# Pre-norm attention and ternary FFN on eight cores: order of the front, projection order with a lead of one tile, and the last tile's scalars

## What was changed

The halo rows of x are loaded first, into 16 partitions next to each other, and no longer over a cleared buffer. The first column block of V's weights comes in quarters between the tiles of x. ScalarE applies the normalisation of tiles 0, 5 and 7, and loads its table ahead of them; the clearing of Vt goes from VectorE to GpSimd. TensorE runs the first eight tiles of V in quarters of four matmuls in a written order. In the tail LEAD goes from 3 to 1, with three half tiles and the rest of tile 0 ahead; the projection's tiles follow whole, the transposes come behind a tile's first group, and three buffers hold the projection's result in place of four. For the last tile ScalarE makes the reciprocal root from the last block's squares, and the centring is shared by both engines.

```diff
-LEAD = 3
+ACT_APPLIES = (0, 5, 7)
+LEAD = 1
...
-    ymid = place("ymid", D, F32, at_f)
-    junk = place("junk", D, BF16, at_wp + 57344)
+    ymid = place("ymid", D, F32, at_f + 49152)
+    junk = place("junk", D, BF16, at_f + 65536)
     xre = place("xre", D, F32, at_f + 16384)
-    abuf = place("abuf", 4 * D, F32, at_f + 24576)
+    abuf = place("abuf", 3 * D, F32, at_f + 24576)
...
-    lead = [("p", t_, ng) for ng in range(4) for t_ in range(LEAD)]
-    rest = [("p", t_, ng) for t_ in range(LEAD, NT) for ng in range(4)]
+    lead = [("p", t_, ng) for t_, ng in ((0, 0), (0, 1), (1, 0), (1, 1), (2, 0), (2, 1), (0, 2), (0, 3))]
+    rest = [("p", t_, ng) for t_ in range(LEAD, NT) for ng in range(4) if ("p", t_, ng) not in lead]
...
-        j = s - 2 if s < FFN0 else s - 3
-        return j if job(j) and s != FFN0 else None
+        return s - 3 if job(s - 3) else None
...
         def _(q):
+            q.dma_start(out=xhalo[0:8, :], in_=x_hbm[0:8, :]).then_inc(x_in[0], 16)
+            q.dma_start(out=xhalo[8:16, :], in_=x_hbm[OWN + HALO:OWN + 2 * HALO, :]).then_inc(x_in[0], 16)
             q.dma_start(out=ident[:], in_=ident_in).then_inc(ident_in_sem, 16)
-            q.wait_ge(halo_zero, 1)
-            q.dma_start(out=xhalo[0:8, :], in_=x_hbm[0:8, :]).then_inc(x_in[0], 16)
-            q.dma_start(out=xhalo[64:72, :], in_=x_hbm[OWN + HALO:OWN + 2 * HALO, :]).then_inc(x_in[0], 16)
-            q.wait_ge(applied, 9)
+            q.wait_ge(*x_applied(7))
+            q.wait_ge(*x_applied(8))
...
             load_x(1)
-            load_v(0, 0, 0, HALFW)
             load_x(2)
-            load_v(1, 0, HALFW, FULLW)
-            for u in range(3, 9):
-                load_x(u)
-            load_v(2, 1, 0, FULLW)
+            load_x(3)
+            load_quarter(0)
+            load_x(4)
+            load_quarter(1)
+            load_x(5)
+            load_quarter(2)
+            g_.memset(Vt[:], 0.0).then_inc(vt_clear, 1)
+            load_x(6)
+            load_quarter(3)
+            load_x(7)
+            load_x(8)
+            load_v(1)
...
+            g_.wait_ge(vt_made, 56)
...
-                t.wait_ge(applied, u + 1)
+                t.wait_ge(*x_applied(u))
+                rows = x_rows(u)
...
-                        last = t.transpose(tpx[half][:, k8 * 128:(k8 + 1) * 128],
-                                           ls(u)[:, kc * 128:(kc + 1) * 128], ident[:])
+                        last = t.transpose(tpx[half][:, k8 * 128:k8 * 128 + rows],
+                                           ls(u)[0:rows, kc * 128:(kc + 1) * 128], ident[0:rows, 0:rows])
...
+            def v_part(n, i):
+
+                v_tile(n, 4 * i, 4 * i + 4)
...
                 if k0 == 0:
-                    if vt == 0:
-                        t.wait_ge(vw_in[0 if ng == 0 else ng + 1], 16)
+                    if vt == 0 and ng:
+                        t.wait_ge(vw_in[ng - 1], 16)
                     t.wait_ge(tx_v, min(vt + 1, 8) + 1)
                     t.wait_ge(tx_s, min(vt + 1, 8) + 1)
                     v_bank_free(n)
-                elif n == 0:
-                    t.wait_ge(vw_in[1], 16)
+                if n == 0:
+                    t.wait_ge(vq_in[k0 // 4], 16)
                 for kc in range(k0, k1):
                     last = t.matmul(vbanks[n % 4][:], lnT[:, kc * TOK + 128 * vt:kc * TOK + 128 * vt + 128],
                                     vwbf[:, (ng % 2) * FULLW + kc * NB:(ng % 2) * FULLW + (kc + 1) * NB],
...
             x_transposes(0)
             x_transposes(1)
-            for n in range(len(V_ITEMS)):
+            x_transposes(2)
+            v_part(0, 0)
+            x_transposes(3)
+            v_part(1, 0)
+            v_part(0, 1)
+            v_part(1, 1)
+            v_part(2, 0)
+            v_part(2, 1)
+            x_transposes(4)
+            v_part(0, 2)
+            v_part(1, 2)
+            v_part(2, 2)
+            v_part(3, 0)
+            v_part(3, 1)
+            x_transposes(5)
+            v_part(3, 2)
+            v_part(0, 3)
+            v_part(1, 3)
+            v_part(2, 3)
+            x_transposes(6)
+            v_part(3, 3)
+            v_tile(4, 0, 16)
+            v_part(5, 0)
+            v_part(5, 1)
+            x_transposes(7)
+            v_part(5, 2)
+            v_part(5, 3)
+            v_part(6, 0)
+            x_transposes(8)
+            v_part(6, 1)
+            v_part(6, 2)
+            v_part(7, 0)
+            v_part(6, 3)
+            v_part(7, 1)
+            v_part(7, 2)
+            v_part(7, 3)
+            for n in range(8, len(V_ITEMS)):
                 if V_ITEMS[n][1] == 8:
                     v_halos(n)
-                    continue
-                v_tile(n, 0, 8)
-                if n + 2 <= 8:
-                    x_transposes(n + 2)
-                v_tile(n, 8, 16)
+                else:
+                    v_tile(n, 0, 16)
 
             t.wait_ge(padded, 4)
-            t.wait_ge(vt_made, 56)
             for G in range(STEPS + LAG_T):
                 g, h = G - LAG_S, G - LAG_T
 
...
-            for i in range(4, 4 * LEAD):
+            for i in range(4, len(lead)):
...
-                    tail_mm(gidx[(stage, t_, ng)], 0, 16)
+                    if gidx[(stage, t_, ng)] >= len(lead):
+                        tail_mm(gidx[(stage, t_, ng)], 0, 16)
                     j = turned(s_)
-                    if ng == (2 if s_ < FFN0 else 0) and j is not None:
+                    if ng == 0 and j is not None:
...
-            s.wait_ge(consts, 2)
-            for u in range(9):
+            def x_rstd(u):
                 rstd(mvc(u, 2), mvc(u, 1), u + 1, var_ready, epsv).then_inc(rstd_ready, 1)
-                if u:
-                    x_copy(u - 1)
-                if u in (5, 7):
-                    v_copy(u - 4)
+
+            def x_apply(u):
+                rows = x_rows(u)
+                s.wait_ge(var_ready, u + 1)
+                s.wait_ge(s_own.sem, s_own.on(s.activation(mvc(u, 2)[0:rows], mvc(u, 1)[0:rows], AF.Ln,
+                                                          bias=epsv[0:rows, :])))
+                s.wait_ge(s_own.sem, s_own.on(s.activation(mvc(u, 2)[0:rows], mvc(u, 2)[0:rows], AF.Exp, scale=-0.5)))
+                s.wait_ge(s_own.sem, s_own.on(s.activation(mvc(u, 3)[0:rows], mvc(u, 0)[0:rows], AF.Identity,
+                                                          scale=mvc(u, 2)[0:rows])))
+                if u >= 2:
+                    s.wait_ge(half_tx, 2 * (u - 2) + 2)
+                s.activation(ls(u)[0:rows, :], xs(u), AF.Identity, scale=mvc(u, 2)[0:rows],
+                             bias=mvc(u, 3)[0:rows]).then_inc(applied_s, 1)
+
+            s.wait_ge(consts, 3)
+            s.activation(warm[:], warm[:], AF.Exp)
+            x_apply(0)
+            x_copy(0)
+            x_rstd(1)
+            x_rstd(2)
+            x_copy(1)
+            x_rstd(3)
+            x_copy(2)
+            x_copy(3)
+            x_rstd(4)
+            x_copy(4)
+            x_apply(5)
+            x_copy(5)
+            x_rstd(6)
+            v_copy(1)
+            x_copy(6)
+            v_copy(3)
+            x_apply(7)
+            x_rstd(8)
+            x_copy(7)
+            v_copy(5)
             x_copy(8)
-            for n in range(5, len(V_ITEMS)):
+            v_copy(7)
+            for n in range(8, len(V_ITEMS)):
                 if n % 2 or V_ITEMS[n][1] == 8:
                     v_copy(n)
 
...
+                    if j:
                         s.wait_ge(y_sq, j)
-                    s.activation(squares(s_, j), at(j), AF.Square, accum_out=sc(j, 4)).then_inc(a_sq, 1)
+                    s.activation(junk[:], at(j), AF.Square, accum_out=sc(j, 4)).then_inc(a_sq, 1)
...
                 if u == NT - 2:
                     s.wait_ge(f_sq, NT - 1)
                     for ng in range(4):
+                        if ng == 3:
+                            s.wait_ge(y_in[(NT - 1) % 2], 16 * ((NT - 1) // 2 + 1))
+                            s.activation(yt(NT - 1), yt(NT - 1), AF.Identity, bias=sc(NT - 1, 8), scale=-1.0
+                                         ).then_inc(last_y, 1)
                         s.wait_ge(last_made, ng + 1)
                         s.activation(block(junk, ng), block(ft(NT - 1), ng), AF.Square,
                                      accum_out=fin[:, 4 + ng:5 + ng]).then_inc(last_sq, 1)
                 if u == NT - 1:
-                    rstd(fin[:, 11:12], fin[:, 10:11], NT, f_var, epsv).then_inc(f_rstd, 1)
-                    s.wait_ge(f_bias, NT)
-                    s.wait_ge(y_in[u % 2], 16 * (u // 2 + 1))
-                    for ng in range(4):
-                        s.activation(block(yt(u), ng), block(yt(u), ng), AF.Identity,
-                                     bias=fin[:, 12:13]).then_inc(last_y, 1)
+                    s.wait_ge(last_sq, 4)
+                    s.wait_ge(f_var, NT)
```

(157 more changed lines are left out.)

18 lines of the change are left out of this document (7 added, 11 removed).

## The computation

```python
def attn(x):                       # 32 heads of 64, window of 8
    q, k, v = split(x @ qkv_w.T)
    attn = (q @ k.T) * scale
    attn = softmax(where(m != 0, attn * m, -inf))
    return (attn @ v) @ proj_w.T + proj_b

def ffn(x):
    xn = (x - mean) * rsqrt(var + 1e-5) * ln_weight + ln_bias
    return (xn @ sign(weight).T) * max(abs(weight)) * gamma + beta

x = x + layernorm(attn(layernorm(x)))
x = x + layernorm(ffn(layernorm(x)))
```

## Where the time went without the edit

| | before |
|---|---|
| median of 3 executions, us | 693.56 (692.74 to 693.9) |
| profiled execution, its own time, us | 693.35 |
| its span in the profile, us | 691.8 |
| TensorE busy, us | 633.5 (92%) |
| VectorE busy, us | 429.9 (62%) |
| ScalarE busy, us | 338.4 (49%) |
| GpSimd busy, us | 236.1 (34%) |
| first matmul of V starts at, us | 29.40 |

### Its profile

How to read it: one execution, slowest core, us unless ns; L and a number is a source line. 1 busy time by engine, 2 the same in 40 slices (tenths; PEclk the granted TensorE clock), 3 DMA queues, 4 the chain that set the end, 5 groups by cost and what they waited for, 6 DMA issues and landing times.

```text
span 691.8 us, 13015 instructions; the slowest of 8 cores (688.5 to 691.8 us)
## 1 busy us (share of the span) xinstructions
PE 633.5 (92%) x3736; PEld 340.4 (49%) x3792; DVE 429.9 (62%) x805; ACT 338.4 (49%) x1018; POOL 236.1 (34%) x391
## 2 busy tenths in 40 slices
PE   0599999998999999999999998999999998898993
PEld 0344444445566666666666665444454444343441
DVE  6797301112667777777777777323698758877665
ACT  0222110101678888888888888602444415444333
POOL 2012232121767766666667777400001000000000
PEclk9999999999999999999999999999999999999997
DMA  8994959930336666656666663970634595653553
GB/s 195 279 245 118 187 86 158 172 65 1 62 64 124 127 128 130 124 126 125 126 125 124 125 122 77 166 186 18 195 122 153 177 294 152 200 181 123 164 200 122
DMA packets 18101, 98.06 MB, mean 142 GB/s; under 512 B 2274, under 2 KB 2274, under 8 KB 11490
## 3 DMA queue, kind: packets, MB, share of 16 engines
q0 software_dynamic: 10656, 67.11, 44.0%
q1 hardware_dynamic: 7378, 30.12, 16.7%
HBM read 114.00 MB, written 16.78 MB: 189 GB/s over the span
## 4 chain that ended last, share of the span: by engine, by line
PE 76%; issue 8%; DVE 8%; ACT 3%; DMA 3%; POOL 1%; DVEq 0%; ACTq 0%; SPq 0%; POOLq 0%
PE bank L596 32%; PE bank L658 22%; PE bank L557 13%; DVE bnst L872 3%; PE bank L612 2%; PE bank L620 2%; PE bank L631 2%; DMA bet<-bias_bc 2%; DMA xhalo<-x_shard 1%; DVE ymid L1030 1%; ACT junk L861 1%; DVE fbuf L986 1%; PE bank L722 1%; PE bank L573 1%; PE bank L621 0%
## 5 line engine op out<-in xcount | busy, mean ns | idle before, releaser
L596 PE MATMUL bank<-lnT,wbf 128*128 128x347 bf16 (+2 forms) x1249 | 244.5, 337 | 3.6 <-POOL Vt L484 2.0
L596 PEld LDWEIGHTS bank<-lnT,wbf 128*128 128x128 bf16 x1280 | 122.8, 98 | 85.8 <-issue 2.5
L798 ACT ACTIVATE tstrip<-tstrip,soft 128x144 f32<-128x144 f32 x256 | 102.9, 403 | 37.8 <-DVE soft L966 36.8
L456 POOL TENSOR_TENSOR tstrip<-tstrip,maskb 128x288 f32<-128x288 f32 x128 | 93.5, 731 | 78.3 <-DVE tstrip L904 78.1
L557 PE MATMUL bank<-vwbf,lnT 128*128 128x512 bf16 x499 | 113.1, 383 | 6.0 <-ACT lnT L731 5.2
L658 PE MATMUL bank<-Wp,attnT 128*128 128x512 bf16 x500 | 113.7, 382 | 1.2 <-DVE attnT L961 0.6
L658 PE MATMUL bank<-Wf,attnT 128*128 128x512 fp8e4 x512 | 114.1, 385 | 0.0
L904 DVE TENSOR_TENSOR tstrip<-bank,maskm 128x288 f32<-128x288 f32 x128 | 58.2, 454 | 51.4 <-PE bank L612 50.9
L557 PEld LDWEIGHTS bank<-vwbf,lnT 128*128 128x128 bf16 x512 | 49.5, 98 | 66.4 <-issue 10.3
L658 PEld LDWEIGHTS bank<-Wf,attnT 128*128 128x128 bf16 x512 | 50.8, 100 | 61.4 <-issue 3.7
L658 PEld LDWEIGHTS bank<-Wp,attnT 128*128 128x128 bf16 x512 | 50.0, 99 | 59.0 <-issue 2.6
(11 more groups left out here) (109 smaller groups left out, 713.0 us busy)
## 6 DMA issues: line engine op xcount, KB each, us to landing
fwstage<-ffn_wt SPq DMA_DIRECT2D x32, 512.0 KB, 6.1
wbf<-qk_strips POOLq DMA_DIRECT2D x32, 512.0 KB, 5.8
xbuf<-x_shard POOLq DMA_DIRECT2D x8, 1024.0 KB, 13.9
Wp<-proj_wt POOLq DMA_DIRECT2D x4, 2048.0 KB, 32.0
xre<-x_shard POOLq DMA_DIRECT2D x8, 1024.0 KB, 8.4
y_scratch<-abuf POOLq DMA_DIRECT2D x8, 1024.0 KB, 5.7
ybuf<-y_scratch SPq DMA_DIRECT2D x8, 1024.0 KB, 8.4
out<-fbuf POOLq DMA_DIRECT2D x7, 1024.0 KB, 10.4
```

Of the source, the lines that this page charges most:

```text
L456: g_.tensor_add(ts3(g)[:, 2 * i:2 * i + 2, :], ts3(g)[:, 2 * i:2 * i + 2, :], window(maskb, g, i)).then_inc(biased, 1)
L596: last = t.matmul(qkbanks[gg % 3][:, 0:wd], wslot(2 * ph + is_k)[:, kc * 128:(kc + 1) * 128], lnT[:, kc * TOK + c0:kc * TOK + c0 + wd], st ...
L798: last = s.activation(ts3(m)[:, u, :], ts3(m)[:, u, :], AF.Exp, bias=neg_max(m)[:, u:u + 1], accum_out=total(m)[:, u:u + 1])
```

## A guess before measuring

TensorE was taken to set the end almost everywhere, so only its idle time could be won: 693.6 - 11 - 9 - 2.5 = 671 us, taken as 672 because gaps tend to return at a lower clock; range 666 to 680.

## On the chip

Change in run time: -2.3%.

| | before | after |
|---|---|---|
| median, us | 693.29 | 676.90 (676.60 to 677.80) |
| ratio to before | 1 | 0.9765 [0.9749, 0.9782] |
| profiled execution, its own time / span, us | 693.35 / 691.8 | 676.98 / 675.4 |
| TensorE busy, us | 633.5 | 627.9 |
| halo matmuls of V start at, us | 68.63 | 59.31 |

The medians are of four executions each. The change took off 16.4 us (2.35%). The last five lines, each from the slowest core's trace, say where. Counted from the start, TensorE is 9.3 us ahead at the halo matmuls (V's product for the halo rows, behind the first eight tiles) and 11.5 us ahead at the start of Q and K. At the first matmul of the FFN only 1.4 us of this lead are left. The FFN then gives 15.3 us, and the end gives nothing.

What follows compares the result with a forecast made beforehand.

Steps and rivals of the forecast that it cites:

- The front: V's first eight tiles: earlier start near 17 us, few gaps, halo matmuls at about 57.5 us; -11 us.
- The seam to the FFN: Projection into FFN: less idle time and slow clock worth 14 us, less new projection waits; net -9 us.
- about 2 and 3 us: Projection: TensorE waits at the first two turned tiles, as the chain starts sooner while weight strips come slowly.
- The tail: Last squares to first final pass: 4.3 us becomes about 1.8 without the way back to VectorE; -2.5 us.
- The way to the other side: Lead of one tile: TensorE waits 3 us in seven projection steps; front bound by x; about 695 us; slower 0.03.

## Review

### Why the prediction was right, and where it was off

**The main cause.** TensorE, which bounds this kernel, starts V's tiles sooner and waits less between them: with the new front alone the kernel took 682.1 us beside 694.48, 12.6 of some 17 us that the parts give when each is run alone. Within the front it is the order in which the tiles of x, the quarters of V's weights and the work on them follow each other. With the halo rows first and the clearings off VectorE, but the old order, the kernel took 691.72 us beside 693.69 (ratio 0.9975), and TensorE reached the halo matmuls, which stand behind the first eight tiles, at 67.62 us, before at 68.63. With the new order too, and VectorE doing all nine applications, it reached them at 61.20; with ScalarE's three, at 59.31. So of 9.3 us on the slowest cores the start is worth 1.0, the order 6.4 and ScalarE's share 1.9; in the mean over eight cores it is 1.9, 6.4 and 1.5 of 9.8. The rest of the 16.4 us is the new lead of the projection: with it alone the kernel took 689.66 us beside 694.48, 4.4 us less.

**The front, forecast -11 us.** The direction and the reason, idle time of TensorE, were right. The prediction put a start near 17 us, 36 us of work and a few gaps together to have the halo matmuls at about 57.5, which leaves 4.5 us for the gaps. TensorE did take up the first tile of its own rows at 17.02 us, but the gaps and slow stretches were longer, and the halo matmuls came at 59.31: -9.3 us. V's first matmul came at 23.11 us. The transposes of the next tile stand before it in TensorE's order, and they waited 2.58 us, the largest gap of this stretch, for VectorE's copy of the first tile, which in VectorE's own order stands behind the third tile's statistics (17.93 to 20.5 us). Beside this the prediction missed 2.2 us at the start of the attention. There TensorE waited 2.0 us for GpSimd's last copies into Vt, though it reads Vt only three steps later. The change moves that wait to the first reader. It is still in the trace with the start of the front alone and gone with the whole front. Together the front gave 11.5 us in the traces; that this meets the forecast of 11 is luck, since 2.2 us that nobody had counted made up for the 1.8 us of longer gaps.

**The seam to the FFN, forecast -9 us.** This term was mis-sized: it is -4.0 us. The prediction took 14 us off for the FFN's idle time and slow clock and added 5 us of waits in the projection. The first half was right. From its first to its last matmul the FFN takes 113.6 us, before 129.0; 0.9 of these 15.3 us is a batch of 16 transposes that moved into the projection, so waits and clock gave 14.4. The second half was too small. From the point at which the last values of the attention are out to the first matmul of the FFN there are 113.2 us, before 101.9: 0.9 us of moved transposes and 10.4 us of loss, not 5. The two waits that the prediction named, "about 2 and 3 us", are 5.2 and 1.7 us, and a third for the last block of the projection's weights is 0.7. The low clock behind the first wait costs 2.4 us: 16 transposes and 64 matmuls take 17.1 us there and 14.7 at full clock. With the new projection alone the kernel gained 4.4 us (689.66 beside 694.48), so the net of this term is about half of the forecast. The prediction gave the cause of the lateness rightly: without the five weight strips that the first two steps carry, the kernel took 671.77 us beside 694.48, 5.8 us less, and the wait of 5.2 us was gone. It forgot that a gap is paid twice, as a wait and as slow matmuls behind it, a thing that it had itself counted for the FFN.

**The tail, forecast -2.5 us.** This term failed. The prediction took the chain over ScalarE and VectorE, from the last squares to the first final pass, to be the path that sets the end. The chain was shortened, from 4.3 to 2.4 us where 1.8 was forecast, and the first final pass comes 1.6 us sooner behind the last matmul (4.54 us, before 6.14), but the end does not. With the old last tile put back the kernel took 677.7 us (ratio 0.976), with the new one 676.9 (0.9765). With the last tile's second normalisation left out altogether it took 676.56 (0.9762). In all three the span ends 11.8 to 12.2 us behind the last matmul. The path that sets the end is GpSimd's. It issues the store of the last tile but one 0.9 us behind the last matmul, waits until it has landed, and then its closing instruction, a DRAIN, runs for 6.26 us (6.10 before). In the changed kernel GpSimd closes at 675.2 us and the span ends at 675.4; SyncE, behind the stores of the last tile, had closed at 672.8. Before, SyncE closed at 691.6 and GpSimd at 691.5 (on the other cores SyncE between 1.2 us later and 0.5 us sooner), so the scalar chain with its stores was just as long as GpSimd's path, and shortening it only uncovered that. What GpSimd does in its DRAIN the profile does not show.

**The sum.** -11 - 9 - 2.5 gave 671 us, and 672 was the forecast; in the two traces the terms are -11.5 (front and start of the attention), -1.2 more to the last values of the attention, -4.0 (seam) and +0.3 (tail), together -16.4, and 676.9 lies in the range of 666 to 680. The -1.2 is no work of the change that I can name: before, a few matmuls near 433 us ran at the low clock behind a wait of 1.6 us (5 in 2.34 us, where five take 1.24 at full clock), and after the same wait they did not.

The way to the other side, TensorE waiting 3 us in each of seven projection steps, did not come: it waited in the first two steps that transpose, and from the third transposes on VectorE was in time.

### What to carry to other kernels

Look at the last wait of each tile before asking for an earlier start: here VectorE started 9 us sooner and TensorE got 1 us of it, because a load of weights stood ahead of the third tile. A smaller lead moves work from an overloaded stage into an earlier one, so price the first steps of the earlier stage with everything they already carry, and add the low clock to each gap. Before shortening the scalars at the end, list when each engine's queue closes, GpSimd's too: here its last store and its DRAIN set the end. And hold a releaser that a view infers against the time at which that engine was done: the view of waits named TensorE's queue, which had closed 12 us earlier. In the changed kernel SyncE closed 2.4 us before GpSimd (1.1 to 2.5 on the eight cores), so by my estimate up to that much can be won by giving GpSimd's last store to another queue; it was not tried.

### What the runs showed of the hardware

**The end behind the last matmul.** Over nine kernels with eight cores each, the span ended 11.6 to 12.8 us behind TensorE's last matmul, whether 0, 4.5 or 6.3 us of normalisation followed it. GpSimd's part of it is 0.91 us to the issue of its last store, 4.3 to 5.0 us from there to the start of its DRAIN, and 6.10 or 6.26 us of DRAIN. On all 72 cores the end came 0.21 to 0.23 us behind the later of GpSimd's and SyncE's DRAIN. TensorE's ended 0.05 us behind its last matmul.

**VectorE behind GpSimd's clearing.** With the start of the front alone GpSimd cleared Vt from 5.38 to 12.37 us. An application on VectorE that was issued at 8.33 us, on 16 partitions and 2048 elements, took 5.12 us and ended at 13.45. Without ScalarE's share the clearing ran from 5.88 to 12.88 us, and the same application, issued at 12.58, took 1.38. Both ended 1.08 us behind the clearing (times of GpSimd's instructions are rough). Statistics that ran wholly during the clearing, at 9.82 us, took 2.47 us for four, as elsewhere. The Trainium skill, "SBUF — State Buffer", section "SBUF: two separate sides", has the shared port pair of VectorE and GpSimd as "an exclusive lock, not a bandwidth split": of a VectorE operation in a two-port mode and a GpSimd operation, the one that starts first holds the pair for its whole instruction, and the other is blocked. The trace agrees, with 5.12 against 1.38 us; that this application runs in such a mode no run here shows. In the changed kernel ScalarE does that first application. It took 2.09 us at 8.96, beside the clearing, and 2.09 us for a full tile at 33.78, beside none.

**The clock behind a gap.** Behind a wait of 5.22 us, 16 transposes took 1.86 us, not 1.06, at a granted clock of 0.50, and 62 matmuls 15.04, not 13.76. Behind one of 2.31 us, 64 took 15.66, not 13.98, and behind one of 1.74 us 63 took their full-clock 13.98. A wait of 1.6 us in the attention was followed by slow matmuls in the kernel before (5 in 2.34 us) and by none in the changed one. So the price of a wait here was its length and, behind it, nothing in some cases and up to 2.4 us in others.
